# Centred values, a bonus that PSUM adds up, and elementwise work handed from VectorE to GpSimd in a two-layer attention and RWKV kernel

## The chip, the cores and the metric

The kernel runs on all 8 cores of one Trainium2 chip. Every core gets 8 of the 64 sequences and works on them alone. The metric is the device time of the slowest core in microseconds. The kernel before took 130.35 us (median of three runs, 130.16 to 131.35).

Five engines of a core matter: PE (TensorE, matrix products), DVE (VectorE), ACT (ScalarE), POOL (GpSimd) and SP, which only starts transfers. Each runs its own list of instructions in order, and waits at semaphores for the others. POOL can't read or write PSUM here: all its operands lie in SBUF.

## What is computed

Layer 0 is grouped-query attention of x (64 tokens, 256 features) over a context, with an output product, a residual and a layer norm. Layer 1 is an RWKV block. Cut to what the change touches:

```python
xn = _ln(x, ln1_w, ln1_b); sx = shifted xn - xn
x5 = xn[:, :, None] + sx[:, :, None] * (maa_stack + xxx)      # five mixes
r, k, v, g = products of x5 with Wr, Wk, Wv, Wg;  g = silu(g)
def step(s, rkvw):                       # 32 heads of 8 x 8, 64 time steps
    a = k_t[:, :, :, None] * v_t[:, :, None, :]
    out = einsum('bhk,bhkd->bhd', r_t, u * a + s)
    return (a + w_t[:, :, :, None] * s, out)
m = jnp.mean(a4, axis=-1, keepdims=True)                      # a4: out, 8 per head
var = jnp.mean((a4 - m) ** 2, axis=-1, keepdims=True)
att = ((a4 - m) * rsqrt(var + EPS)) * gn_w + gn_b
x = x + att * g @ Wo.T                                        # then a gated FFN
```

The state starts from s0, a part of the context. out is linear in v and s0 along the head's last axis d. So subtracting the mean over d from v and from s0 gives a4 - m at once.

## The kernel before

A core takes its 8 sequences as two groups i = 0, 1 of four (256 tokens, 512 columns in two feature halves). A tile m = 0, 1 is 128 tokens of a group. Each engine's program is a list of calls written out by hand, `name(i, m)` or `name(i, b, gp)`, and these lists alone set the order. On PE every matrix product goes through one helper (L275), transposes are L340 (`tr`), L375 (`tr1`) and L525 (`tr2`). A 32-bit matmul leaves two records in the trace, a transpose one.

The order of a group is this. Attention: `qk` (scores), `softmax` on DVE (maximum and subtraction), `expo` on ACT, `tr`, `pt_ev` (copy out of PSUM), `pv`, `rcpf`, `o_ev`, then `wo`, `residual0`, `spread0`, `ugf`, `x0f`, `spread1`, `normal1`, `tr1`, `xn1f`. Mixes: `w1mm`, a tanh made of exp, 1 + exp (`xxxp`, `xxgp` on DVE), logarithm and exp again (`xxxf`, `xxgf`), `w2mm`, and `mixes` or `mixb`, with `add_x0` (DVE, L713) and `add_x` (POOL, L1138 and L1140) for the sum with xn. Products: `dec1`, `v1mm`, `k1mm`, `r1mm`, `dec2`, `gmm`.

The recurrence: for pairs of state columns d = 0..3, PE repeats v over partitions (`vrep`), DVE makes k times v (`outer`, L729), scans over time (`scan`, L738, two instructions of 512 columns) and the result is multiplied by r (`receivep` on POOL, L1129; the last one, `receive(1,3)`, on DVE, L743). `acc` sums over a head's rows. Beside it runs the bonus u*k*r*v (`rk1f`, `rukmm`, `bonusf`). The gate g is made of `ge` (exp, ACT), `gatep` (1 + exp, DVE, helper line L683), `gatef` (logarithm and exp, ACT), `ggate` (DVE), `gatew` (ACT).

The end of a group: `attf` copies the sum to SBUF, `centerb` and `centerg` multiply bonus and sum by the centring matrix into one PSUM tile, `squareg`, `varg`, `rsqrtg` give the deviation, `xhgf` and `gate` (two operations, L756 and L758) the gated result, `wo1`, `res2`, `spread2`, `normal2`, `tr2`, `xn2f`, `shift2`, `mixk`, `mixr`, and the FFN `fkmm`, `frmm`, `kkf`, `fvmm`, `rgatep`, `rkf`, `outf` (L794), `store`.

Of the kernel before, what the change touches and what calls it, by code (L numbers as in the profile page):

```python
# [1236 lines left out]
```

## Time and profile before

| what | value |
|---|---|
| median of three runs | 130.35 us |
| the profiled execution | 130.75 us |
| its span on the slowest core (6) | 128.9 us, so 1.85 us lie around it |
| spans of the 8 cores | 127.1 to 128.9 us |
| busy: PE, DVE, ACT, POOL | 114.6, 98.8, 78.7, 49.1 us |
| chain that ended last | PE 48%, DVE 33%, issue 6%, DMA 5%, ACT 4% |

A busy PE is not a PE at its peak, since matmuls overlap. All times below are from the start of a core's span. A row of the timeline has start, duration, engine, line, operation, output and inputs, shapes, count, and in brackets the idle time before it with what ended it. Core 6 is shown where no other is named.

### The profile page before, as it was taken

The page shows a single profiled execution, that of the slowest core. Times are in us where ns is not written, and L with a number is a line of the kernel's source. Part 1 is how long each engine was busy: PE and PEld are TensorE (multiplying, and loading weights), DVE is VectorE, ACT ScalarE, POOL GpSimd, SP SyncE. Part 2 cuts the span into 40 slices and gives each one's busy share as a digit, 9 for nine tenths or more (in the row PEclk, how much of TensorE's full clock was granted, in tenths as well). Part 3 has the DMA queues.
Part 4 walks back from the last instruction along what each step waited for, and adds up shares of the span by engine and source line. Part 5 has one row for each costly group of instructions (what it writes and reads, how often), then busy time and mean ns, then how long its engine had stood idle before and what let it go on. Part 6 is the DMA issues. An engine that isn't in the chain of part 4 may idle for free.

```text
span 128.9 us, 2471 instructions; the slowest of 8 cores (127.1 to 128.9 us)
## 1 busy us (share of the span) xinstructions
PE 114.6 (89%) x898; PEld 72.5 (56%) x898; DVE 98.8 (77%) x197; ACT 78.7 (61%) x201; POOL 49.1 (38%) x52
## 2 busy tenths in 40 slices
PE   6949999999999999899999998999848499799990
PEld 5726534454666476668756665764215227487880
...
DMA packets 3484, 6.73 MB, mean 52 GB/s; under 512 B 1040, under 2 KB 1936, under 8 KB 3216
## 3 DMA queue, kind: packets, MB, share of 16 engines
...
q8 instruction: 7, 0.11, 0.4%
...
## 4 chain that ended last, share of the span: by engine, by line
PE 48%; DVE 33%; issue 6%; DMA 5%; ACT 4%; SPq 1%; DVEq 0%
PE bank L275 42%; DVE wide L738 11%; DMA w_sb<-w 5%; DVE wide L729 5%; PE bank L340 5%; DVE mid L706 3%; DVE stat L637 3%; DVE x L660 2%; DVE mid L665 1%; DVE mid L776 1%; DVE mid L789 1%; ACT wide L861 1%; DVE mid L794 1%; DVE stat L639 1%; DVE mid L654 1%
## 5 line engine op out<-in xcount | busy, mean ns | idle before, releaser
L275 PE MATMUL bank<-mid,w_sb 128*128 128x256 f32 (+3 forms) x160 | 27.7, 355 | 1.4 <-ACT mid L930 0.9
L275 PEld LDWEIGHTS bank<-mid,w_sb 128*128 128x128 f32 (+2 forms) x160 | 21.5, 183 | 7.1 <-issue 2.5
L1140 POOL TENSOR_TENSOR mid<-mid,xn 128x512 f32<-128x512 f32 x8 | 10.5, 1316 | 37.5 <-DVE mid L706 37.2
L738 DVE TENSOR_TENSOR_SCAN wide<-bank,wide 128x512 f32<-128x512 f32 x16 | 18.6, 1204 | 0.3
L1129 POOL TENSOR_TENSOR wide<-small,wide 128x1024 f32<-128x1024 f32 x7 | 16.3, 2353 | 0.0
L275 PE MATMUL bank<-wide 128*64 128x512 f32 x64 | 16.1, 610 | 0.0
L275 PE MATMUL bank<-w_sb,mid 128*128 128x256 f32 x48 | 12.2, 398 | 2.0 <-DVE mid L758 1.9
L275 PE MATMUL bank<-small,cst 32*128 32x512 f32 (+1 forms) x40 | 12.2, 589 | 1.7 <-DVE wide L729 1.4
L861 ACT COPY wide<-bank 128x512 f32<-128x512 f32 x16 | 9.2, 583 | 5.9 <-PE bank L340 5.8
L614 DVE TENSOR_REDUCE mx<-bank 128x8 f32<-128x512 f32 x16 | 11.0, 685 | 1.8 <-PE bank L275 1.6
L618 DVE TENSOR_TENSOR wide<-bank,mx 128x512 f32<-128x512 f32 x16 | 11.1, 691 | 1.1
L729 DVE TENSOR_TENSOR wide<-small,bank 128x1008 f32<-128x1008 f32 x8 | 9.5, 1184 | 2.5 <-PE bank L275 2.5
L275 PEld LDWEIGHTS bank<-w_sb,mid 128*128 128x128 f32 x48 | 8.8, 193 | 3.8 <-DVE mid L758 2.3
L340 PEld LDWEIGHTS bank<-cst,wide 128*128 128x128 f32 x64 | 6.8, 141 | 6.9 <-issue 3.4
L855 ACT ACTIVATE wide<-wide 128x512 f32<-128x512 f32 x16 | 9.6, 626 | 1.2 <-DVE wide L618 1.0
L340 PE MATMUL bank<-cst,wide 128*128 128x128 f32 x64 | 10.1, 283 | 0.0
L275 PE MATMUL bank<-wide,cst 128*32 128x128 f32 (+1 forms) x160 | 10.0, 369 | 0.0
L1064 POOL TENSOR_TENSOR wide<-small,cst 128x512 f32<-128x512 f32 x6 | 6.2, 1046 | 6.0 <-DMA cst<-consts 6.0
L275 PEld LDWEIGHTS bank<-small,cst 32*128 32x128 f32 (+1 forms) x40 | 4.1, 184 | 6.5 <-issue 3.6
L275 PE MATMUL bank<-small,w_sb 128*128 128x256 f32 (+1 forms) x24 | 5.9, 389 | 1.8 <-DMA w_sb<-w 1.8
L275 PEld LDWEIGHTS bank<-wide 128*64 128x64 f32 x64 | 3.5, 135 | 5.5 <-issue 3.8
L275 PEld LDWEIGHTS bank<-wide,cst 128*32 128x32 f32 x160 | 4.7, 115 | 3.3 <-issue 3.3
...
## 6 DMA issues: line engine op xcount, KB each, us to landing
...
```

What stands on the lines that cost most here:

```text
L275: return nc.tensor.matmul(out, lhsT, rhs, start=start, stop=stop, skip_group_check=True)
L340: last = nc.tensor.transpose(T[i]["bank"][2][:, p * P:(p + 1) * P], T[i]["prob"][b % 2][:, at:at + P], C["ident"])
L614: v.tensor_reduce(m, sc, AXX, ALU.max).then_inc(S["mx"], 1)
L618: v.tensor_tensor(t["prob"][b % 2][:, gp * GROUP:(gp + 1) * GROUP].rearrange("p (k s) -> p k s", k=KV), sc, m.unsqueeze(2).broadcast_to([P ...
L637: v.bn_stats(stats(T[i], k, m), tile(src, m)).then_inc(S[done], 1)
L729: v.tensor_tensor(columns(T[i]["a"], d)[:, :, :, 1:L], for_both_columns(T[i]["k1"])[:, :, :, 0:L - 1], columns(T[i]["vrep"][:, :], 0)[:, : ...
L738: v.tensor_tensor_scan(column(T[i]["a"], j), T[i]["bank"][0][:, :], column(T[i]["a"], j), 0.0, ALU.mult, ALU.add).then_inc(S["s"], 1)
L855: s.activation(probs, probs, ACT.Exp).then_inc(S["exp"], 1)
L861: s.copy(T[i]["probT"][b % 2][:, gp * GROUP:(gp + 1) * GROUP], T[i]["bank"][2][:, :]).then_inc(S["pt_ev"], 1)
L1064: g.tensor_tensor(T[i]["kbd"][:, b * GROUP:(b + 1) * GROUP].rearrange("p (k s) -> p k s", k=KV), T[i]["kT"][:, b * L:(b + 1) * L].unsqueez ...
L1129: g.tensor_tensor(a, for_both_columns(T[i]["r1"]), a, ALU.mult).then_inc(S["rsp"], 1)
L1140: g.tensor_tensor(seqs(T[i]["mix"][n]), seqs(T[i]["mix"][n]), now(T[i]["xn1"][:, :]), ALU.add)\
```

## The change

Values are centred ahead of time. `wvv` is loaded untransposed, `centerw` (PE, four 128x128 matmuls) multiplies it by `center8`, and `wcf` (ACT) copies it back, so v comes out centred; `meanf` and the new `restf` (POOL) take the mean from s0. `bonusf` writes the bonus back into its PSUM bank, and `acc` adds onto it. With that `attf`, `centerb`, `centerg` and the tiles att and bonus go (four ACT copies, eight 128x256 matmuls); `squareg` and `xhgf` read the sum in PSUM.

From DVE to POOL go: both `gatep`, the mix sum of group 1 (`add_x1`), the second half of `gate` for group 0 (`gateb`), and three of four output additions (`outp`). All lists are written in another order.

```diff
+            def centerw(i):
+                pe.wait_ge(S["w1a_in"], 16)
+                pe.wait_ge(S["cst2_in"], 16)
+                pe.wait_ge(S["q_ev2"], 4)
+                for c in range(2):
+                    for h in range(2):
+                        last = mm(T[1]["bank"][3][:, c * E + h * P:c * E + (h + 1) * P], Wc("wvv", h, c * P), C["center8"])
+                last.then_inc(S["wc_mm"], 1)
...
-                    last = mm(two(T[i]["bank"][1][:, :])[:, c, :], s8u[:, c * P:(c + 1) * P], half(T[i]["rk1"], c))
+                    last = mm(two(T[i]["bank"][1][:, :])[:, c, :], s8u[:, c * P:(c + 1) * P], half(T[i]["rk1"], c),
+                              c == 0, True)
...
-                              T[i]["a"][:, n * CM:(n + 1) * CM], q == 0, q == 1)
+                              T[i]["a"][:, n * CM:(n + 1) * CM], False, q == 1)
...
-                v.tensor_tensor(T[i]["bonus"], T[i]["bank"][1][:, :], T[i]["v1"], ALU.mult).then_inc(S["bonus"], 1)
+                v.tensor_tensor(T[i]["bank"][1][:, :], T[i]["bank"][1][:, :], T[i]["v1"], ALU.mult).then_inc(S["bonus"], 1)
...
-                act.wait_ge(S["cen_mm"], 2 * i + m + 1)
-                s.activation(tile(T[i]["sq2"], m), of_bank(T[i], 3, m), ACT.Square).then_inc(S["sqg"], 1)
+                s.activation(two(tile(T[i]["sq2"], m)), of_tile(T[i]["bank"][1][:, :], m), ACT.Square).then_inc(S["sqg"], 1)
...
+            def outp(i, m):
+                pool.wait_ge(S["rk"], 2 * i + m + 1)
+                g.tensor_tensor(tile(T[i]["res"], m), tile(T[i]["rr"], m), tile(T[i]["x2"], m), ALU.add)\
+                    .then_inc(S["outp"], 1)
+            def gateb(i, m):
+                pool.wait_ge(S["yg0"], 2 * i + m + 1)
+                y = tile(T[i]["xhg"], m)
+                g.tensor_tensor(two(y), two(y), of_tile(T[i]["ggb"], m), ALU.add).then_inc(S["ygp"], 1)
+            def gatep(i):
+                pool.wait_ge(S["ge"], i + 1)
+                g.tensor_scalar(T[i]["gg"], T[i]["gg"], 1.0, LN_MAX, ALU.add, ALU.min).then_inc(S["ge1"], 1)
+            def add_x1(i):
+                n = MIXES[0]
+                pool.wait_ge(S["mix"], 2 * MIX_DVE * i + 2)
+                g.tensor_tensor(seqs(T[i]["mix"][n]), seqs(T[i]["mix"][n]), now(T[i]["xn1"][:, :]), ALU.add)\
+                    .then_inc(S["xvp"], 1)
...
-          "wvv": rows(L1["Wv"].T[:, v_order]), "wg": rows(L1["Wg"].T[:, v_order]), "woo": rows(L1["Wo"].T[v_order]), "fr": rows(L1["ffn_Wr"].T),
+          "wvv": rows(L1["Wv"][v_order]), "wg": rows(L1["Wg"].T[:, v_order]), "woo": rows(L1["Wo"].T[v_order]), "fr": rows(L1["ffn_Wr"].T),
```

DVE from the last pairs of group 1's recurrence to the end of group 0's, before. wide1 is group 1's state, bank4 its decay, mid0 what belongs to group 0's end; L749 is `xhgf`, L756 and L758 are `gate`, L683 is `gatep`.

```order
L729 TENSOR_TENSOR wide1<-small1,bank6 128x16x63
L683 TENSOR_SCALAR small1<-small1 128x512
L738 SCALAR_TENSOR_TENSOR wide1<-bank4,wide1 128x512 x2
L729 TENSOR_TENSOR wide1<-small1,bank6 128x16x63
L718 TENSOR_TENSOR small1<-small1,bank5 128x512
L738 SCALAR_TENSOR_TENSOR wide1<-bank4,wide1 128x512 x2
L749 TENSOR_TENSOR mid0<-bank2,small0 128x256
L756 TENSOR_TENSOR mid0<-mid0 128x256
L758 TENSOR_TENSOR mid0<-mid0 128x256
L723 TENSOR_TENSOR small1<-bank5,small1 128x512
L743 TENSOR_TENSOR wide1<-small1,wide1 128x1024
```

The same place of the change (`xhgf` is L753, `gate` L760, `bonusf` L727, `res2` L767, `receive` L747).

```order
L733 TENSOR_TENSOR wide1<-small1,bank6 128x16x63
L753 TENSOR_TENSOR mid0<-bank1,small0 128x256
L742 SCALAR_TENSOR_TENSOR wide1<-bank4,wide1 128x512 x2
L722 TENSOR_TENSOR small1<-small1,bank5 128x512
L733 TENSOR_TENSOR wide1<-small1,bank6 128x16x63
L760 TENSOR_TENSOR mid0<-mid0 128x256
L742 SCALAR_TENSOR_TENSOR wide1<-bank4,wide1 128x512 x2
L727 TENSOR_TENSOR bank5<-bank5,small1 128x512
L767 TENSOR_TENSOR mid0<-bank2,x0_0 128x256
L747 TENSOR_TENSOR wide1<-small1,wide1 128x1024
```

`gatep(1)` is gone from DVE, `xhgf(0, 0)` and the first half of `gate(0, 0)` now stand among the scans, and `res2(0, 0)` stands ahead of `receive(1, 3)`.

POOL of the change from the last mix of group 0 to the end. L1162 is `receivep`, L1150 `gatep`, L1168 `add_x1`, L1178 and L1180 `add_x`, L1155 `rk1f`, L1146 `gateb`, L1140 `outp`.

```order
L1162 TENSOR_TENSOR wide<-small,wide 128x1024 [waits s_s,s_r1]
L1150 TENSOR_SCALAR small<-small 128x512 [waits s_ge]
L1168 TENSOR_TENSOR mid<-mid,xn_1 128x512 [waits s_mix]
L1105 TENSOR_TENSOR wide<-restr,s0m 128x64 [waits s_x0,s_s0]
L1180 TENSOR_TENSOR mid<-mid,xn_1 128x512 [waits s_mix] x2
...
L1162 TENSOR_TENSOR wide<-small,wide 128x1024 [waits s_s] x3
L1162 TENSOR_TENSOR wide<-small,wide 128x1024 [waits s_s,s_r1]
L1150 TENSOR_SCALAR small<-small 128x512 [waits s_ge]
L1155 TENSOR_TENSOR small<-small 128x512 [waits s_r1,s_k1]
L1162 TENSOR_TENSOR wide<-small,wide 128x1024 [waits s_s]
L1146 TENSOR_TENSOR mid<-mid 128x256 [waits s_yg0]
L1162 TENSOR_TENSOR wide<-small,wide 128x1024 [waits s_s]
```

Before, POOL ran all `add_x` of group 1, then five `receivep`, `rk1f` and two `receivep` with nothing between; now `receivep(0, 0)` and `gatep(0)` stand ahead of group 1's mixes, `gatep(1)` in the middle, and `gateb(0, 0)` ahead of the last `receivep`.

PE around the output product of attention (L279 with w_sb,small is `wo`, L344 is `tr`), in the change:

```order
L279 MATMUL bank<-w_sb,small 128x256 x2
L344 MATMUL bank<-cst,wide 128x128 x4
L279 MATMUL bank<-cst,w_sb 128x128 x4
L279 MATMUL bank<-w_sb,small 128x256 x2
L344 MATMUL bank<-cst,wide 128x128 x4
```

Before, `wo(0, 0)` and `wo(0, 1)` followed each other; now `tr(1, 1, 0)` and `centerw` (the row with cst,w_sb) stand between them.

## Rows read from the trace of the kernel before

**Rows 1.** The cores: span, mean granted TensorE clock.
```profile
core 1: 128.6 us, clock 0.987
...
core 5: 127.7 us, clock 1.000
core 6: 128.9 us, clock 0.987
```
**Rows 2.** Busy time by stretch: us, each engine's busy us, PEclk, DMA share, GB/s.
```profile
30.00:45.00 15.00, 14.85 (x161) 8.65 (x160) 12.07 (x30) 11.41 (x30) 0.00 (x0) 1.00 0.01 2
...
90.00:100.00 10.00, 7.01 (x35) 3.01 (x36) 9.87 (x11) 3.76 (x10) 10.00 (x5) 1.00 0.00 1
100.00:110.00 10.00, 8.07 (x38) 4.19 (x37) 7.73 (x17) 4.13 (x13) 0.76 (x2) 0.83 0.00 1
```
**Rows 3.** The chain that ended last: start, us, what.
```profile
64.09 8.48 PE bank L275 x68
```
**Rows 4.** Timeline of PE in the attention: one `qk`, four `qk`.
```profile
16.17 1.03 PE L275 MATMUL bank<-wide 128*64 128x512 f32 x4
...
23.51 3.65 PE L275 MATMUL bank<-wide 128*64 128x512 f32 x16
```
**Rows 5.** Timeline of PE: both `wo`, the start of `w1mm(0)`, one `fkmm`.
```profile
37.36 1.89 PE L275 MATMUL bank<-w_sb,small 128*128 128x256 f32 x8
...
46.24 1.13 PE L275 MATMUL bank<-xn,w_sb 128*128 128x256 f32 x4
...
122.14 1.05 PE L275 MATMUL bank<-mid,w_sb 128*128 128x128 f32 x8
```
**Rows 6.** Timelines of DVE (`decp(0)`) and of POOL (`add_x(0, 3)`).
```profile
57.34 1.19 DVE L683 TENSOR_SCALAR mid<-mid 128x128 f32<-128x128 f32 x1
...
57.18 1.26 POOL L1138 TENSOR_TENSOR mid<-mid 128x512 f32<-128x512 f32 x1
```
**Rows 7.** Timeline of DVE from `gatep(0)` to the start of group 0's end.
```profile
72.17 0.43 DVE L683 TENSOR_SCALAR small<-small 128x512 f32<-128x512 f32 x1 [0.36 <-ACT small L996]
72.60 1.66 DVE L706 SCALAR_TENSOR_TENSOR mid<-bank,vec_sb,mid 128x256 f32<-128x256 f32 x4
74.17 0.68 DVE L713 TENSOR_TENSOR mid<-mid,xn 128x512 f32<-128x512 f32 x1
...
94.19 0.66 DVE L683 TENSOR_SCALAR small<-small 128x512 f32<-128x512 f32 x1
94.77 2.33 DVE L738 TENSOR_TENSOR_SCAN wide<-bank,wide 128x512 f32<-128x512 f32 x2
...
100.95 0.39 DVE L749 TENSOR_TENSOR mid<-bank,small 128x256 f32<-128x256 f32 x1
...
102.36 0.69 DVE L723 TENSOR_TENSOR small<-bank,small 128x512 f32<-128x512 f32 x1
```
**Rows 8.** Timeline of POOL: one `add_x`, five `receivep`.
```profile
76.84 1.18 POOL L1140 TENSOR_TENSOR mid<-mid,xn 128x512 f32<-128x512 f32 x1 [0.94 <-DVE mid L706]
...
82.95 11.61 POOL L1129 TENSOR_TENSOR wide<-small,wide 128x1024 f32<-128x1024 f32 x5
```
**Rows 9.** Timeline of PE: `acc(0)`, `wo1(0, 0)`, `acc(1)`.
```profile
91.81 1.92 PE L275 MATMUL bank<-wide,cst 128*32 128x512 f32 x16
...
102.39 1.60 PE L275 MATMUL bank<-w_sb,mid 128*128 128x256 f32 x4 [1.93 <-DVE mid L758]
103.92 3.09 PE L275 MATMUL bank<-wide,cst 128*32 128x512 f32 x16
```
**Rows 10.** Timeline of DVE of core 5: `scan(1, 3)`, `mixk(1, 1)`, the last `outf`.
```profile
98.97 2.33 DVE L738 TENSOR_TENSOR_SCAN wide<-bank,wide 128x512 f32<-128x512 f32 x2
...
120.12 0.61 DVE L776 SCALAR_TENSOR_TENSOR mid<-mid,vec_sb,xn 128x128 f32<-128x128 f32 x2
...
125.10 0.43 DVE L794 TENSOR_TENSOR mid<-mid 128x256 f32<-128x256 f32 x1
```
**Rows 11.** Timeline of DVE, core 6: the last `outf`.
```profile
126.34 0.42 DVE L794 TENSOR_TENSOR mid<-mid 128x256 f32<-128x256 f32 x1
```

More of the change, by code:

```diff
@@ L570, in _ @@
             w2mm(1, 3); w2mm(1, 4); v1mm(1); vrep(0, 3); dec1(1); k1mm(1); r1mm(1); dec2(1); vrep(1, 0)
-            rukmm(0); gmm(1); vrep(1, 1); centerb(0, 0); centerb(0, 1); vrep(1, 2); acc(0, 0); acc(0, 1)
-            vrep(1, 3); centerg(0, 0); centerg(0, 1); varg(0, 0); rukmm(1); varg(0, 1); wo1(0, 0); acc(1, 0)
-            acc(1, 1); centerb(1, 0); wo1(0, 1); centerg(1, 0); tr2(0, 0); centerb(1, 1); centerg(1, 1)
-            varg(1, 0); varg(1, 1); tr2(0, 1); fkmm(0, 0); wo1(1, 0); wo1(1, 1); fvmm(0, 0); frmm(0, 0)
@@ L575, in _ @@
-            tr2(1, 0); frmm(0, 1); tr2(1, 1); fkmm(0, 1); fkmm(1, 0); frmm(1, 0); frmm(1, 1); fkmm(1, 1)
-            fvmm(0, 1); fvmm(1, 0); fvmm(1, 1)
+            rukmm(0); gmm(1); vrep(1, 1); acc(0, 0); acc(0, 1); vrep(1, 2); vrep(1, 3); varg(0, 0); rukmm(1)
+            varg(0, 1); wo1(0, 0); acc(1, 0); acc(1, 1); tr2(0, 0); varg(1, 0); wo1(0, 1); varg(1, 1)
+            fkmm(0, 0); wo1(1, 0); wo1(1, 1); tr2(0, 1); fvmm(0, 0); frmm(0, 0); tr2(1, 0); frmm(0, 1)
+            tr2(1, 1); fkmm(0, 1); frmm(1, 0); fkmm(1, 0); fkmm(1, 1); frmm(1, 1); fvmm(0, 1); fvmm(1, 0)
@@ L578, in _ @@
+            fvmm(1, 1)
         @block.vector
@@ L815, in _ @@
-            gatep(0); mixes(1, 0); mixes(1, 1); add_x0(1); outer(0, 2); mixes(1, 2); scan(0, 1); outer(0, 3)
-            decp(1); scan(0, 2); ggate(0); scan(0, 3); outer(1, 0); bonusf(0); scan(1, 0); outer(1, 1)
-            scan(1, 1); outer(1, 2); gatep(1); scan(1, 2); outer(1, 3); ggate(1); scan(1, 3); xhgf(0, 0)
-            gate(0, 0); bonusf(1); receive(1, 3); xhgf(0, 1); res2(0, 0); gate(0, 1); spread2(0, 0)
-            normal2(0, 0); res2(0, 1); spread2(0, 1); xhgf(1, 0); shift2(0, 0); mixk(0, 0); mixr(0, 0)
@@ L820, in _ @@
-            normal2(0, 1); xhgf(1, 1); gate(1, 0); gate(1, 1); shift2(0, 1); res2(1, 0); spread2(1, 0)
-            res2(1, 1); spread2(1, 1); normal2(1, 0); mixr(0, 1); mixk(0, 1); normal2(1, 1); shift2(1, 0)
-            mixk(1, 0); rgatep(0, 0); rgatep(0, 1); mixr(1, 0); shift2(1, 1); mixr(1, 1); rkf(0, 0); mixk(1, 1)
-            outf(0, 0); rgatep(1, 0); rgatep(1, 1); rkf(0, 1); outf(0, 1); rkf(1, 0); outf(1, 0); rkf(1, 1)
-            outf(1, 1)
+            k_ev(0); kbdf(0, 0); k_ev(1); v_ev(0); v_ev(1); softmax(0, 0, 0); softmax(0, 0, 1)
@@ new lines, in _ @@
+            softmax(1, 3, 1); o_ev(1, 1); xxxp(0); xxgp(0); o_ev(1, 2); shift1(0); mixes(0, 0); mixes(0, 1)
+            o_ev(1, 3); mixes(0, 2); add_x0(0); residual0(1, 0); spread0(1, 0); decp(0); residual0(1, 1)
+            spread0(1, 1); ugf(1, 0); ugf(1, 1); x0f(1, 0); x0f(1, 1); spread1(1, 0); spread1(1, 1)
+            normal1(1, 0); normal1(1, 1); outer(0, 0); scan(0, 0); xxgp(1); xxxp(1); outer(0, 1); shift1(1)
+            mixes(1, 0); mixes(1, 1); mixes(1, 2); outer(0, 2); scan(0, 1); scan(0, 2); decp(1); outer(0, 3)
@@ new lines, in _ @@
+            ggate(0); scan(0, 3); outer(1, 0); bonusf(0); scan(1, 0); outer(1, 1); scan(1, 1); outer(1, 2)
+            xhgf(0, 0); scan(1, 2); ggate(1); outer(1, 3); gate(0, 0); scan(1, 3); bonusf(1); res2(0, 0)
+            receive(1, 3); spread2(0, 0); xhgf(0, 1); normal2(0, 0); gate(0, 1); xhgf(1, 0); xhgf(1, 1)
+            shift2(0, 0); mixk(0, 0); res2(0, 1); gate(1, 0); spread2(0, 1); gate(1, 1); res2(1, 0)
+            normal2(0, 1); spread2(1, 0); mixr(0, 0); res2(1, 1); normal2(1, 0); spread2(1, 1); shift2(0, 1)
```

156 lines of the change are left out of this document (83 added, 73 removed).

## The prediction

> **What bounds the kernel now.** I read the cores first. In the profiled execution the slowest core is 6, and it and core 1 are about 1 us longer than the rest [rows 1]. Then the busy time by stretch. Up to about 66 us PE has hardly a gap: 14.85 of 15 us are busy in the attention [rows 2]. The chain of waits agrees, and at 64.09 it holds PE for 8.48 us on end [rows 3]. From 72.60 on it is DVE: 9.87 of 10 us busy between 90 and 100, PE only 7.01, while POOL is full too (10.00) [rows 2]. So the recurrence is DVE's, with POOL just behind. After the last scan (98.71 plus its length on core 6, 101.0) comes the end of both groups and the FFN, 25.7 us to the last output addition at 126.76 [rows 7, 11], where DVE and PE hand work to each other.
>
> One fact matters for every comparison. On core 5 the same stretch goes from 101.30 to 125.53, which is 24.2 us [rows 10]. The 1.5 us come from TensorE's clock. PE is idle for 1.93 us before `wo1(0, 0)`, then the granted clock in 100 to 110 is 0.83 of full speed on core 6, a mix of the two levels 1.2 and 2.4 GHz, and `acc(1)` takes 3.09 us where `acc(0)` took 1.92 [rows 2, 9]. Core 5 kept 1.000 throughout [rows 1]. I compare like with like: the changed kernel has a PE gap at the same place, so I expect some core of eight to pay the same.
>
> **The change, part by part.** All differences are against core 6's times; a plus is later.
>
> *Attention, up to wo(0, 0): +0.4.* The work is the same, the order isn't. One `qk` among other work takes 1.03 us, in a run of four 0.91 [rows 4]. The old order has 4 lone ones before `wo`, the new one 7: 3 x 0.12 = 0.36. PE has no gap to hide it [rows 2]. Against that, `v_ev` and the first `softmax` come about 0.3 us sooner behind `k_proj`. Since PE bounds, that gives nothing. Bounds: -0.3 to +0.7.
>
> *centerw: +1.3.* Four 128x128 matmuls are the 8 records of one `fkmm`, 1.05 us [rows 5]. They stand ahead of `wo(0, 1)`, in the stretch from `wo(0, 0)` (37.36) to `w1mm(0)` (46.24) [rows 5], where PE is full. `tr(1, 1, 0)` is also ahead of `wo(0, 1)` now, so tile 1's residual, two norms and transpose start 1.65 us later relative to tile 0, and `tr(1, 2, 1)`, once a filler ahead of `tr1(0, 1)`, follows it. 1.05 is the least if PE stays full; I add 0.2 for a new gap at `tr1`. Nothing is lower than 0 only if the waits for the norms had hidden it, which is a rival. `wcf`, one copy on ACT, stands there too. Together +1.65 at `w1mm(0)`.
>
> *From w1mm(0) to the first mixes of group 1 (72.60): back to +1.1.* Behind `w1mm(0)` PE waits for the tanh chain and the mixes, and has gaps to catch up in; `o_ev(1, 3)` now stands ahead of `mixes(0, 2)`, so `wo(1, 0)` loses less than the rest. What limits the catch-up is POOL's neighbour effect: `decp(0)` is a 128x128 operation and took 1.19 us, ending just when POOL's `add_x` did (57.18 + 1.26 = 58.44) [rows 6]. POOL is busy there in the new order as well. `gatep(0)` leaves DVE just ahead of the mixes (0.43, [rows 7]), but `mixes(1, 0)` then waits for `w2mm(1, 0)`, which is behind `gmm(0)` and `vrep(0, 2)` on PE. I count nothing for that removal. Bounds at 72.60: 0 to +2.0.
>
> *The recurrence on DVE: -0.4.* Out go `add_x1`, whose place is 74.17 to 74.77, 0.60, and `gatep(1)`, 94.19 to 94.77, 0.58 [rows 7]. In come `xhgf(0, 0)` and the first half of `gate(0, 0)`: 0.39 and 0.42 as three operations fill 100.95 to 102.36 [rows 7]. So -1.18 + 0.78 = -0.40, and the last scan ends 0.7 us later than before. What hides the rest on POOL: I price `gatep` there like an `add_x`, 1.18 [rows 8], the nearest row of 128x512; between a third of it (one input, no contention) and the 2.32 of a `receivep` (11.61 / 5) [rows 8]. On POOL two `gatep`, `add_x1`, and the small sums of s0 come to about 4.3 us in its full stretch (3 x 1.18 and 0.8), and `receivep(0, 0)` moves out of it into a gap. By my count `outer(1, 0)` has 0.8 us to spare over `vrep(1, 0)`, and `ggate(1)` has 2.3 us over the chain `receivep(0, 3)`, `acc(0)`, `squareg`, `ge(1)`, `gatep(1)`, `gatef(1)`. `gateb(0, 0)` holds back `receivep(1, 2)` until about 102.6, and `acc(1)` needs it only after `receive(1, 3)` at 103.9.
>
> *The end: -1.45.* On core 5 DVE is nearly full from the last scan (101.30) to `mixk(1, 1)` (120.12 + 0.53) [rows 10]. Out go `xhgf(0, 0)` and both halves of `gate(0, 0)`, 1.41 with their gaps (100.95 to 102.36) [rows 7], the second half of `gate(0, 1)` and `outf(0, 0)`, 0.8 together: -2.2. At the very end PE takes some back. In the old order `mixk(1, 1)` came last and one `fkmm` and three `fvmm` followed; now `fkmm(1, 0)`, `fkmm(1, 1)`, `frmm(1, 1)` and three `fvmm` are still to do, 0.75 us more: -1.45. The centring matmuls and `attf` copies, taken out, count in this: they are what lets `squareg` follow `acc` directly, but the wait they remove is in DVE's shadow. The last addition stays on DVE; the other three on POOL end earlier than it, and with their stores are hidden. If PE's backlog is absent, it is -2.2.
>
> The sum: +0.4 + 1.25 - 0.55 - 0.4 - 1.45 = -0.75. The profiled execution, 130.75, would become 130.0. It stands 0.4 above the median of 130.35, so the forecast is **129.6 us**.
>
> *A rule against it.* The row of `decp(0)` shows a DVE operation held until POOL's ended [rows 6]. The Trainium skill, page "SBUF — State Buffer", section "SBUF: two separate sides", has the reason: DVE and GpSimd share a port pair as an exclusive lock, taken by 2-port modes, or by a DVE operation with two SBUF inputs against a GpSimd one that reads. By that rule work given to POOL is not free for DVE. This case's trace agrees, 1.19 us at `decp(0)`. In my sum it costs nothing more, since `receivep(1, 2)` ends before `receive(1, 3)` begins; where it doesn't, it is the third rival.
>
> **The rivals.**
> *The clock stays up in the end.* The new PE gaps lie elsewhere (after `vrep(1, 3)`, ahead of `rukmm(1)`), and a low clock at 92 to 100 us costs little, as only 7.01 of 10 us are used [rows 2]. Then no core pays the 1.5 us: 128.1. For it: in the profiled execution only cores 1 and 6 paid. Against: PE still idles about 1.3 us ahead of `acc(1)`.
> *centerw is hidden.* If the chain through norms and ACT, not PE, sets `w1mm(0)`, the 1.25 us vanish: 128.3. For it: the chain of waits runs over DVE and ACT there for a while. Against: PE's 14.85 of 15 us.
> *POOL too late by a little.* `receivep(1, 2)`, behind `gateb(0, 0)`, still runs when DVE reaches `receive(1, 3)`, or `vrep(1, 0)` comes after `outer(1, 0)` is due. Each needs POOL 1 us later than counted and then costs about 0.8: 130.4.
> *POOL becomes the bound, slower.* The place is `gatep(1)`: DVE's `ggate(1)` waits for it and holds back `outer(1, 3)` and `scan(1, 3)`. If a `gatep` costs p on POOL, the end comes 2 x (p - 1.18) - 2.3 later. It decides from p = 2.7, where the gain is gone; at p = 3.5 it is 129.6 + 2.3 = 131.9. No row shows a GpSimd operation with one input and two steps of arithmetic. For it: POOL is full from 80 to 100. Against: two steps of 1.18 after one another would make only 2.4.
>
> **How the numbers follow.** Forecast 0.48, its own range 128.8 to 130.4. Clock stays up 0.17, centerw hidden 0.11, POOL late by a little 0.12, POOL the bound 0.12. The range 127.9 to 131.2 leaves out the worse half of the slower rival and the combination of the two faster ones. About 1% is what a measurement tells from no change, so faster means below 129.05, slower above 131.65. Faster: 0.17 + 0.11 + 0.10 of the forecast's own range = 0.38. Slower: 0.12 and 0.01 of the rest. Same: 0.49.
>
> **What would show it.** In the new profile: `w1mm(0)` at about 47.9 and `mixes(1, 0)` at about 73.7 for the early loss; the last scan's end at about 101.7; the stretch from there to the last addition 24.3 us on a core with a low clock in it, 22.8 on one without; `gatep` on POOL near 1.2; no idle time of DVE ahead of `ggate(1)`, `xhgf(0, 0)`, `gate(0, 0)`. The prediction is wrong if the scans end before 100.7, or if DVE waits for POOL anywhere between 75 and 100.

## The result and the profile after

The changed kernel takes **129.29 us** (median of four runs, 129.18 to 129.66), the kernel before 130.62 us beside it. The ratio is 0.989, with a 95% interval of 0.985 to 0.994. A second set, timed with the last experiments, gave 129.07 against 130.92, ratio 0.989 (0.986 to 0.992). With every kernel here some executions have one half of the chip at a lower clock than the other and take some per cent longer; the ratios leave these out, the medians hold all, and where too few others are left no ratio is given. The forecast was 129.6, the range 127.9 to 131.2. The profiled execution took 129.26 us, its span on the slowest core, again core 6, is 127.4 us.

The page of the changed kernel:

```profile
PE 113.1 (89%) x890; PEld 72.4 (57%) x890; DVE 96.9 (76%) x190; ACT 78.4 (61%) x198; POOL 59.7 (47%) x68
...
PEclk9999999999999999999999999999997569999999
...
PE 45%; DVE 33%; issue 9%; DMA 6%; ACT 5%; SPq 1%; DVEq 0%
```

Its cores, to set beside [rows 1]:

```profile
core 1: 127.3 us, clock 0.973
...
core 5: 127.0 us, clock 0.973
core 6: 127.4 us, clock 0.973
```

DVE lost 1.9 us of busy time, POOL gained 10.6. The cores differ by 0.7 us, where they differed by 1.8 before, and all show the same clock, lower than any of before. By stretch (span of time, length, busy us of PE, PEld, DVE, ACT, POOL, then the granted clock):

```profile
30.00:45.00 15.00, 15.00 (x165) 8.87 (x161) 11.87 (x28) 10.82 (x30) 0.53 (x3) 1.00 0.01 2
90.00:100.00 10.00, 6.39 (x33) 2.18 (x30) 9.87 (x11) 3.30 (x7) 9.06 (x5) 0.87 0.00 1
100.00:110.00 10.00, 8.87 (x41) 5.00 (x40) 8.84 (x19) 5.78 (x15) 3.93 (x4) 0.79 0.00 1
```

Against [rows 2] the bounds are the same: PE in the attention, DVE in the recurrence. The low clock begins earlier, 0.87 before 100 us where it was 1.00.

**Stage by stage.** I took the same marks from the timelines of all eight cores: the first `qk`, `wo(0, 0)` and `w1mm(0)` on PE, then on DVE the starts of `outer(0, 0)`, `mixes(1, 0)` and `outer(1, 0)`, the end of the last scan and the end of the last addition. Inside one kernel nearly all these distances agree to 0.02 us between cores (not the first, which is 0.25 longer on cores 1 and 4 of the changed kernel, and not the tail), while the start of the first `qk` moves by 0.7 to 1.2 us from core to core. So a stage can be read to a few hundredths although the whole time can't.

| stage | before | after | difference | predicted |
|---|---|---|---|---|
| first `qk` to `wo(0, 0)` | 21.20 | 21.48 | +0.28 | +0.4 |
| to `w1mm(0)` | 8.87 | 9.57 | +0.70 | +1.25 |
| to `outer(0, 0)` | 19.89 | 19.60 | -0.29 | |
| to `mixes(1, 0)` | 6.47 | 6.83 | +0.36 | both: -0.55 |
| to `outer(1, 0)` | 12.99 | 13.17 | +0.18 | |
| to the last scan's end | 15.45 | 15.56 | +0.11 | both: -0.4 |
| tail, PE's clock up | 24.23 | 21.86 | -2.37 | -1.45 |
| tail, low clock in it | 25.73 | 22.47 | -3.26 | -1.45 |

The 21.86 is from the experiment that kept the clock up (below), as the changed kernel itself had on most cores a tail of 22.47 (22.15 on the shortest). The sum is +1.34 up to the last scan and -2.37 with the clock up, or -3.26 where before had its low clock. On core 6 that is -1.92, and its first `qk` started 0.15 later, which gives the 1.74 us between the ends of the last additions, 126.76 and 125.02.

### The profile page after: what moved, and what is told of

It is laid out like the page before. It is cut to its first block, busy times and chain, and to the rows that moved or that the text cites. A ratio compares the mean times of both kernels' runs of the same rounds, so it can differ in the third digit from the quotient of the medians.

```text
span 127.4 us, 2459 instructions; the slowest of 8 cores (126.7 to 127.4 us)
## 1 busy us (share of the span) xinstructions
PE 113.1 (89%) x890; PEld 72.4 (57%) x890; DVE 96.9 (76%) x190; ACT 78.4 (61%) x198; POOL 59.7 (47%) x68
## 4 chain that ended last, share of the span: by engine, by line
PE 45%; DVE 33%; issue 9%; DMA 6%; ACT 5%; SPq 1%; DVEq 0%
PE bank L279 37%; DVE wide L742 9%; PE bank L344 6%; DMA w_sb<-w 6%; DVE wide L733 5%; DVE stat L644 3%; DVE mid L710 2%; DVE mid L672 1%; DVE mid L781 1%; DVE mid L684 1%; DVE mid L690 1%; ACT stat L881 1%; ACT wide L866 1%; DVE wide L747 1%; DVE x L667 1%
## 5 line engine op out<-in xcount | busy, mean ns | idle before, releaser
L279 PE MATMUL bank<-mid,w_sb 128*128 128x256 f32 (+3 forms) x160 | 27.9, 356 | 2.5 <-ACT mid L935 0.8
L279 PEld LDWEIGHTS bank<-mid,w_sb 128*128 128x128 f32 (+2 forms) x160 | 21.6, 184 | 8.3 <-issue 2.8
L1180 POOL TENSOR_TENSOR mid<-mid,xn 128x512 f32<-128x512 f32 x8 | 9.8, 1237 | 25.3 <-DVE mid L710 24.9
L1162 POOL TENSOR_TENSOR wide<-small,wide 128x1024 f32<-128x1024 f32 x7 | 16.4, 2365 | 1.3 <-DVE wide L742 1.3
L279 PE MATMUL bank<-wide 128*64 128x512 f32 x64 | 16.5, 610 | 0.0
L279 PE MATMUL bank<-w_sb,mid 128*128 128x256 f32 x48 | 13.0, 411 | 1.1 <-DVE mid L781 0.6
L344 PEld LDWEIGHTS bank<-cst,wide 128*128 128x128 f32 x64 | 6.8, 141 | 7.9 <-ACT wide L860 4.1
L279 PEld LDWEIGHTS bank<-w_sb,mid 128*128 128x128 f32 x48 | 9.2, 202 | 3.4 <-DVE mid L781 0.8
L279 PE MATMUL bank<-small,cst 32*128 32x512 f32 x32 | 9.0, 640 | 2.1 <-DVE wide L733 2.1
L344 PE MATMUL bank<-cst,wide 128*128 128x128 f32 x64 | 10.4, 286 | 0.0
L279 PE MATMUL bank<-wide,cst 128*32 128x128 f32 (+1 forms) x160 | 9.3, 346 | 0.5 <-DVE wide L747 0.5
L1140 POOL TENSOR_TENSOR mid<-mid 128x256 f32<-128x256 f32 x3 | 2.2, 728 | 14.2 <-DVE mid L794 14.1
L279 PE MATMUL bank<-small,w_sb 128*128 128x256 f32 (+1 forms) x24 | 6.1, 389 | 1.4 <-DMA w_sb<-w 1.4
L279 PE MATMUL bank<-w_sb,small 128*64 128x64 f32 (+1 forms) x80 | 6.9, 259 | 0.0
L279 PEld LDWEIGHTS bank<-wide 128*64 128x64 f32 x64 | 3.9, 135 | 4.8 <-issue 3.8
```

What stands on the lines that cost most here:

```text
L279: return nc.tensor.matmul(out, lhsT, rhs, start=start, stop=stop, skip_group_check=True)
L344: last = nc.tensor.transpose(T[i]["bank"][2][:, p * P:(p + 1) * P], T[i]["prob"][b % 2][:, at:at + P], C["ident"])
L1162: g.tensor_tensor(a, for_both_columns(T[i]["r1"]), a, ALU.mult).then_inc(S["rsp"], 1)
L1180: g.tensor_tensor(seqs(T[i]["mix"][n]), seqs(T[i]["mix"][n]), now(T[i]["xn1"][:, :]), ALU.add)\
```

## The experiments

All were timed in five rounds beside the kernel before. Each recorded expectation stands ahead of its result. They follow three readings of the new trace: where DVE waits for POOL, where the clock is low, and what the centring costs at the start.

### The gate's addition: POOL or DVE

In the changed kernel, DVE and POOL around `receivep(0, 0)` and `gatep(0)` (L1162, L1150; L684 is `shift1(1)`, L690 `decp(1)`), first DVE:

```profile
71.96 1.74 DVE L684 TENSOR_TENSOR mid<-xn 128x512 f32<-128x512 f32 x1
...
81.75 1.23 DVE L690 TENSOR_SCALAR mid<-mid 128x128 f32<-128x128 f32 x1
```

Then POOL:

```profile
70.79 2.36 POOL L1162 TENSOR_TENSOR wide<-small,wide 128x1024 f32<-128x1024 f32 x1 [1.31 <-DVE wide L742]
73.12 2.36 POOL L1150 TENSOR_SCALAR small<-small 128x512 f32<-128x512 f32 x1
...
81.62 1.26 POOL L1178 TENSOR_TENSOR mid<-mid 128x512 f32<-128x512 f32 x1
...
93.86 1.92 POOL L1150 TENSOR_SCALAR small<-small 128x512 f32<-128x512 f32 x1 [0.27 <-ACT small L1005]
```

`shift1(1)` ends at 73.70, 0.55 after `receivep(0, 0)` at 73.15; free, it takes 0.69. It was held until then, and after it `gatep(0)` took 0.44 more than `gatep(1)`. `decp(1)` ends 0.1 after `add_x` does; the same operation for group 0, `decp(0)`, took 0.20 in this kernel, so 1.03 of its 1.23 us is holding. And a `gatep` costs 1.92 us on POOL, not 1.18. The Trainium skill, page "GPSIMD Engine Reference", section "4.1 Engine selection", calls GpSimd about twice as slow as VectorE for two inputs and near line rate for one input. This case's rows differ: one input with two steps of arithmetic is slower (1.92) than two inputs with one step (1.26 for the `add_x` above), and the measurement decides.

**Both `gatep` back on DVE:**

```diff
-            mixes(1, 0); mixes(1, 1); mixes(1, 2); outer(0, 2); scan(0, 1); scan(0, 2); decp(1); outer(0, 3)
+            gatep(0); mixes(1, 0); mixes(1, 1); mixes(1, 2); outer(0, 2); scan(0, 1); scan(0, 2); decp(1); outer(0, 3)
...
-            xhgf(0, 0); scan(1, 2); ggate(1); outer(1, 3); gate(0, 0); scan(1, 3); bonusf(1); res2(0, 0)
+            xhgf(0, 0); gatep(1); scan(1, 2); ggate(1); outer(1, 3); gate(0, 0); scan(1, 3); bonusf(1); res2(0, 0)
...
-            rk1f(0); e0f(1); meanf(1); add_x(0, 4); receivep(0, 0); gatep(0); add_x1(1); restf(1); add_x(1, 1)
+            rk1f(0); e0f(1); meanf(1); add_x(0, 4); receivep(0, 0); add_x1(1); restf(1); add_x(1, 1)
...
-            receivep(1, 0); gatep(1); rk1f(1); receivep(1, 1); gateb(0, 0); receivep(1, 2); gateb(0, 1)
+            receivep(1, 0); rk1f(1); receivep(1, 1); gateb(0, 0); receivep(1, 2); gateb(0, 1)
```

> The changed kernel with both gatep back on DVE (gatep(0) ahead of mixes(1, 0), gatep(1) ahead of scan(1, 2)). Theory A, POOL's price of 2.36 and 1.92 us for them lies in POOL's slack and moving them relieved DVE by 0.43 and 0.6: DVE's last scan ends 0.5 to 1.0 later than 102.55, and the time rises by about 0.7, to 130.0. Rival B, POOL's 4.3 us hold back v1mm(1), vrep(1, 0) and with them DVE: then POOL is free earlier, v1mm(1) begins at about 75.7 in place of 76.72, and the time falls to 128.9 or stays.

129.86 us, ratio 0.994 (0.992 to 0.996). Theory A holds: the move to POOL pays, by 0.57 us in the medians. The stages of this kernel say how: to `mixes(1, 0)` 6.99 instead of 6.83, to `outer(1, 0)` 12.49 instead of 13.17, to the last scan 16.94 instead of 15.56, together +0.86. So `gatep(0)` was better on DVE, by 0.52: there it costs 0.41, and without its 2.36 us on POOL the `add_x` that `decp(1)` is held behind ends 0.7 sooner, so that `decp(1)` takes 0.52. `gatep(1)` was much worse, by 1.38. Its rows on DVE, and what POOL did (core 4):

```profile
95.61 1.46 DVE L690 TENSOR_SCALAR small<-small 128x512 f32<-128x512 f32 x1
```
```profile
94.42 2.36 POOL L1161 TENSOR_TENSOR wide<-small,wide 128x1024 f32<-128x1024 f32 x1
```

It ends 0.29 after `receivep` does and costs 1.46 us, 1.05 more than `gatep(0)` in the same kernel; the kernel before had 0.66 [rows 7] in another place. So most of what this run lost is the hold that its order brought on. Whether the move of `gatep(1)` would still pay against a place on DVE without a hold wasn't tried: -0.52 and a price of 0.41 would nearly cancel, by an estimate from these rows.

**`gatep` on POOL as one addition of ones** (the clamp of 1 + exp at a maximum is left out):

```diff
-                g.tensor_scalar(T[i]["gg"], T[i]["gg"], 1.0, LN_MAX, ALU.add, ALU.min).then_inc(S["ge1"], 1)
+                g.tensor_tensor(T[i]["gg"], T[i]["gg"], ones[:, :].broadcast_to([P, CM]), ALU.add).then_inc(S["ge1"], 1)
```

> The changed kernel with gatep on POOL as one tensor_tensor addition of ones in place of a tensor_scalar with addition and minimum (the clamp at 2^62 is left out). Theory A: its price falls from 2.36 and 1.92 us to 1.3 us, but that time lay in POOL's slack, since DVE reached outer(1, 0) and ggate(1) without waiting: the time stays within 0.3 us of the changed kernel's 129.3. Rival B, POOL is the hidden bound: v1mm(1) and vrep(1, 0) come 1 us earlier and the end 0.5 us or more.

128.51 us, ratio 0.984 (0.980 to 0.989): the time of rival B, though not by its mechanism. On POOL, then on DVE (core 7):

```profile
73.06 1.48 POOL L1150 TENSOR_TENSOR small<-small,ones 128x512 f32<-128x512 f32 x1
...
93.11 1.04 POOL L1150 TENSOR_TENSOR small<-small,ones 128x512 f32<-128x512 f32 x1 [0.28 <-ACT small L1005]
```
```profile
81.69 0.53 DVE L690 TENSOR_SCALAR mid<-mid 128x128 f32<-128x128 f32 x1
```

The two operations take 0.88 us less each, so the same `add_x` on POOL ends earlier against DVE, and `decp(1)`, still held for 0.33, takes 0.53 instead of 1.23. `mixes(1, 0)` to the last scan is 28.06 instead of 28.74: those 0.68 us are the longer hold and nothing else, since the other rows of DVE in this stage follow each other as in the changed kernel, to 0.02 us. With it, the stage is 0.38 shorter than before, which is what the prediction had (-0.40).

**`shift1(1)` one step earlier**, ahead of `outer(0, 0)`, where POOL isn't in a `receivep`:

```diff
-            normal1(1, 0); normal1(1, 1); outer(0, 0); scan(0, 0); xxgp(1); xxxp(1); outer(0, 1); shift1(1)
+            normal1(1, 0); normal1(1, 1); shift1(1); outer(0, 0); scan(0, 0); xxgp(1); xxxp(1); outer(0, 1)
```

> The changed kernel with shift1(1) on DVE moved ahead of outer(0, 0), into DVE's wait for vrep(0, 0). Theory A, the 1.74 us that it took behind outer(0, 1) are 0.68 of work and 1.06 of being held until POOL's receivep(0, 0) ended: early it takes 0.68 in idle time, mixes(1, 0) begins about 0.8 us sooner than 73.80 (then held by w2mm(1, 0)), and the last scan ends 0.7 sooner; but vrep(1, 0), which ended at 86.86 just as DVE came, may keep 0.4 of that. Time 128.8. Rival B, DVE then waits for PE at mixes(1, 0) or outer(1, 0) for all of it: 129.2 or more.

128.73 us, ratio 0.986 (0.982 to 0.991). DVE of this kernel, then POOL (core 4):

```profile
66.14 0.69 DVE L684 TENSOR_TENSOR mid<-xn 128x512 f32<-128x512 f32 x1 [1.54 <-ACT xn L902]
...
73.67 2.45 DVE L710 SCALAR_TENSOR_TENSOR mid<-bank,vec_sb,mid 128x256 f32<-128x256 f32 x6 [1.47 <-PE bank L279]
```
```profile
73.28 1.93 POOL L1150 TENSOR_SCALAR small<-small 128x512 f32<-128x512 f32 x1
```

It takes 0.69 and `gatep(0)` 1.93 where it had 2.36: the hold worked both ways. The gain is 0.29 at `mixes(1, 0)` (6.54 instead of 6.83) and 0.15 more at `outer(1, 0)`, not the whole 1.05 of the hold, since the mixes now wait 1.47 for PE, which sets them. The time is the 128.8 of theory A, but its 0.8 us at `mixes(1, 0)` isn't there.

**Both together:**

> Both edits together: shift1(1) ahead of outer(0, 0), and gatep on POOL as one addition. Theory A: the chain gatep(0), add_x1(1), v1mm(1), k1mm(1), r1mm(1), vrep(1, 0) is 1 us shorter too, so DVE keeps all of the 0.8 us: 128.5. Rival B: the same time as with the first edit alone, within 0.15 us.

128.29 us, ratio 0.982 (0.978 to 0.987), nearer to theory A than to the 128.73 of the first edit alone. `mixes(1, 0)` at 6.54 and the scans at 28.06 behind it: 0.97 us less than after, where the two alone gave 0.68 and 0.43. `gatep` again lacks its clamp.

### The low clock

PE of the changed kernel (a number in brackets is idle time before):

```profile
95.74 1.13 PE L279 MATMUL bank<-small,cst 32*128 32x512 f32 x4 [2.13 <-DVE wide L733]
...
98.99 2.05 PE L279 MATMUL bank<-small,s8u 128*128 128x256 f32 x4 [1.48 <-DVE small L722]
...
101.68 1.92 PE L279 MATMUL bank<-w_sb,mid 128*128 128x256 f32 x4
103.53 1.36 PE L279 MATMUL bank<-wide,cst 128*32 128x512 f32 x8
105.34 1.06 PE L279 MATMUL bank<-wide,cst 128*32 128x512 f32 x8 [0.45 <-DVE wide L747]
```

`rukmm(1)` takes 2.05 where 1.10 is usual, `wo1(0, 0)` 1.92 against 1.13, and `acc(1)` is mostly back at full clock; before it was `acc(1)` that paid, 3.09 [rows 9]. The granted clock in steps of 5 us, same columns as above:

```profile
95.00:100.00 5.00, 2.78 (x9) 1.46 (x10) 5.00 (x7) 2.15 (x4) 4.33 (x3) 0.74 0.01 2
100.00:105.00 5.00, 4.89 (x17) 2.55 (x15) 4.50 (x6) 2.60 (x6) 3.04 (x2) 0.58 0.00 2
105.00:110.00 5.00, 3.98 (x24) 2.46 (x25) 4.34 (x14) 3.19 (x9) 0.89 (x2) 1.00 0.00 0
```

0.26 of 5 us and 0.42 of 5 us are missing, so about 6.8 us ran at 1.2 GHz instead of 2.4. Of the kernel before, six of eight cores had such a stretch, about half as long: on four it lay between 96 and 101 us, and only on cores 1 and 6 did it fall on `acc(1)`.

**PE kept busy in the two gaps** by 7 matmuls whose result nobody reads:

```diff
-            rukmm(0); gmm(1); vrep(1, 1); acc(0, 0); acc(0, 1); vrep(1, 2); vrep(1, 3); varg(0, 0); rukmm(1)
+            rukmm(0); gmm(1); vrep(1, 1); acc(0, 0); acc(0, 1); vrep(1, 2); hot(4); vrep(1, 3); varg(0, 0); hot(3); rukmm(1)
```

> The changed kernel with seven matmuls of no use (128x256, into a bank of group 0 that nobody reads) in PE's two gaps of 2.1 and 1.5 us ahead of vrep(1, 3) and rukmm(1). Theory A, the low clock from 97 to 104 us follows those gaps and costs what res2(0, 0) waits (0.5 us) and what acc(1) is late: with the gaps filled the granted clock stays at 1.0 there, wo1(0, 0) takes 1.1 us in place of 1.92, and the time falls by 0.6 to 1.0 us, to 128.5. Rival B, the clock falls whatever PE does there, or the wait lies in DVE's queue anyway: time within 0.2 us of 129.3.

128.41 us, ratio 0.983 (0.979 to 0.987), theory A. The clock is 1.000 on core 2, the slowest, and at least 0.996 on the others. Its PE and DVE:

```profile
95.83 1.13 PE L279 MATMUL bank<-small,cst 32*128 32x512 f32 x4 [0.20 <-DVE wide L738]
...
99.08 1.10 PE L279 MATMUL bank<-small,s8u 128*128 128x256 f32 x4 [0.20 <-DVE small L727]
...
101.23 1.13 PE L279 MATMUL bank<-w_sb,mid 128*128 128x256 f32 x4 [0.63 <-POOL mid L1151]
```
```profile
103.13 0.41 DVE L772 TENSOR_TENSOR mid<-bank,x 128x256 f32<-128x256 f32 x1
```

`res2(0, 0)` no longer waits for `wo1(0, 0)`, and the tail is 21.86 on every core. So the low clock costs the changed kernel 0.6 us by the stages, 0.9 by the medians. The Trainium skill, page "TensorE: Matmul & The Clock Gate", section "Part 1: The HAM clock gate", says that throttling is the default state and activity releases it; the trace agrees: where useless work fills the gaps the clock stays at 1.000.

**The kernel before with its gap filled** ahead of `wo1(0, 0)`:

```diff
-            vrep(1, 3); centerg(0, 0); centerg(0, 1); varg(0, 0); rukmm(1); varg(0, 1); wo1(0, 0); acc(1, 0)
+            vrep(1, 3); centerg(0, 0); centerg(0, 1); varg(0, 0); rukmm(1); varg(0, 1); hot(4); wo1(0, 0); acc(1, 0)
```

> The kernel before with four matmuls of no use in PE's gap of 1.93 us ahead of wo1(0, 0). Theory A: the two of eight cores that had the low clock between 102 and 107 us set the kernel's time with 1.5 us; with the gap filled they end with the others, at a span of 127.6, and the time falls by 1.0 to 1.3 us, to 129.3, so the change would have gained nothing against such a kernel. Rival B: the low clock comes from the gaps at 92 to 99 us and is only late on those cores; then it still falls there, and the time stays at 130.4 to 130.6.

129.75 us, ratio 0.994 (0.991 to 0.996). Its `acc(1)`, on core 1:

```profile
103.81 1.95 PE L275 MATMUL bank<-wide,cst 128*32 128x512 f32 x16
```

Theory A is right in that no core has the low clock at `acc(1)` any more. On cores 3, 4 and 5 (0.983 to 0.986) it still fell between 96 and 101 us, with tails of 24.37 to 24.58 instead of 24.24, so it isn't quite out. The kernel before thus lost about 0.85 us to the low clock at `acc(1)` (0.65% of 130.6). With it out of both, the change is worth 129.75 - 128.41 = 1.34 us by the medians, 1.03 by the stages, and not nothing, as the expectation had it.

### The centring alone

**The changed kernel without `centerw` and `wcf`** (values stay uncentred, so this part of the computation is left out). It was timed twice; the rows are from the second set.

```diff
-            pv(0, 3); qk(1, 2, 1); tr(1, 0, 1); wo(0, 0); tr(1, 1, 0); centerw(0); wo(0, 1); tr(1, 1, 1)
+            pv(0, 3); qk(1, 2, 1); tr(1, 0, 1); wo(0, 0); tr(1, 1, 0); wo(0, 1); tr(1, 1, 1)
...
-            pt_ev(1, 1, 0); rsqrt0(0, 0); wcf(0); pt_ev(1, 1, 1); rsqrt0(0, 1); expo(1, 2, 1); rcpf(1, 0)
+            pt_ev(1, 1, 0); rsqrt0(0, 0); pt_ev(1, 1, 1); rsqrt0(0, 1); expo(1, 2, 1); rcpf(1, 0)
```

> The changed kernel without centerw and wcf: the values' weights stay as loaded, so v isn't centred and the output differs. Theory A, centerw stands on the path of a full PE: w1mm(0) begins about 1.1 us earlier than the changed kernel's 47.38 (at 46.3), and about 0.8 of that is left at the first mixes of group 1 (73.80 becomes 73.0) and at the end: 129.3 becomes 128.5. Rival B, centerw is hidden and the 1.1 us come from the new order of transposes and softmax: w1mm(0) stays at 47.2 or later, and the time within 0.2 us of 129.3.

> The changed kernel without centerw and wcf (values are not centred, so the output differs), a second time, for its trace. Theory A, PE is full in the attention and centerw's four matmuls are on the path: w1mm(0) at 46.5 instead of 47.4, mixes(1, 0) at 73.3 instead of 73.8, time 0.4 us under the changed kernel's. Rival B, the norms and copies set w1mm(0), and centerw is hidden: w1mm(0) within 0.2 us of 47.4 and the same time as the changed kernel.

128.89 us (ratio 0.986, 0.982 to 0.990), and again 128.87 (0.988, 0.985 to 0.992), against 129.07 for the changed kernel in the same set. Here the trace decides what the medians can't. PE of the second set, core 2:

```profile
42.13 1.94 PE L279 MATMUL bank<-wide 128*64 128x512 f32 x8
44.49 0.44 PE L379 MATMUL bank<-cst,mid 128*128 128x128 f32 x2 [0.41 <-DVE mid L670]
45.20 0.44 PE L379 MATMUL bank<-cst,mid 128*128 128x128 f32 x2 [0.27 <-DVE mid L670]
```

With `centerw` PE does 1.06 us of it and then runs both `tr1` without a wait:

```profile
39.19 1.06 PE L279 MATMUL bank<-cst,w_sb 128*128 128x128 f32 x8
...
43.08 1.94 PE L279 MATMUL bank<-wide 128*64 128x512 f32 x8
44.95 0.99 PE L381 MATMUL bank<-cst,mid 128*128 128x128 f32 x4
```

Without it PE waits 0.68 us for the layer norm (L670 is `normal1`) instead. `wo(0, 0)` to `w1mm(0)` is 9.41 instead of 9.57, so taking `centerw` out of this order gives back 0.16 us. That is rival B of that run's expectation, within its 0.2. The new order without `centerw` is thus 0.54 longer than the old (8.87), with waits in it that `centerw` fills.

**The kernel before with the centring alone**: old order, all of the elementwise work left on DVE.

```diff
-            qk(1, 2, 0); pv(0, 3); qk(1, 2, 1); tr(1, 0, 1); wo(0, 0); wo(0, 1); tr(1, 1, 0); qk(1, 3, 0)
+            qk(1, 2, 0); pv(0, 3); qk(1, 2, 1); tr(1, 0, 1); wo(0, 0); wo(0, 1); tr(1, 1, 0); centerw(0); qk(1, 3, 0)
...
-            rukmm(0); gmm(1); vrep(1, 1); centerb(0, 0); centerb(0, 1); vrep(1, 2); acc(0, 0); acc(0, 1)
-            vrep(1, 3); centerg(0, 0); centerg(0, 1); varg(0, 0); rukmm(1); varg(0, 1); wo1(0, 0); acc(1, 0)
+            rukmm(0); gmm(1); vrep(1, 1); vrep(1, 2); acc(0, 0); acc(0, 1)
+            vrep(1, 3); varg(0, 0); rukmm(1); varg(0, 1); wo1(0, 0); acc(1, 0)
```

> The kernel before with the centring part alone, on the old order of all lists: centerw behind tr(1, 1, 0), wcf on ACT, meanf and the new restf on POOL, the bonus in PSUM, no attf, centerb, centerg; gatep, add_x0, gate and all output additions stay on DVE. Theory A, the gain of the change lies in taking group 0's end out of the last scan's shadow and work off DVE, and the centring alone pays 1.0 us for centerw against 0.5 to 1.0 us that the shorter chain acc, squareg, varg brings: 130.2 to 131.0. Rival B, the shorter chain is what brings the gain: 129.4 or less.

132.89 us, ratio 1.020 (1.012 to 1.029; the medians give 1.016): slower than either theory had it, and even its shortest execution (131.53, the profiled one) is longer than the longest of the kernel before beside it (131.47). To `w1mm(0)` it loses 0.57 (9.44): in the old order the same four matmuls, again with `wcf`, cost much more than the 0.16 above. The scans are as before, and the tail is 24.11 us on three cores but 25.5 to 25.7 on the other five. PE there, core 7:

```profile
39.87 1.06 PE L276 MATMUL bank<-cst,w_sb 128*128 128x128 f32 x8
...
91.67 1.13 PE L276 MATMUL bank<-small,cst 32*128 32x512 f32 x4 [1.83 <-DVE wide L733]
...
103.30 2.07 PE L276 MATMUL bank<-w_sb,mid 128*128 128x256 f32 x4 [0.56 <-DVE mid L762]
105.31 3.08 PE L276 MATMUL bank<-wide,cst 128*32 128x512 f32 x16
```

The gap ahead of `vrep(1, 2)` was 0.81 before, when `centerb` stood there; now it is 1.83, and `acc(1)` runs at half clock on four cores (0, 3, 5 and 7). Core 2 had its low clock at 111.8 us instead. In the other executions the mean clock of a core went down to 0.916, where the profiled one has 0.960 at the least, so they lost more to it than these rows show. With the clock up, centring alone is 0.57 - 0.12 = 0.45 us slower by the stages.

**The same with PE's gaps filled** by 10 useless matmuls:

```diff
-            rukmm(0); gmm(1); vrep(1, 1); vrep(1, 2); acc(0, 0); acc(0, 1)
-            vrep(1, 3); varg(0, 0); rukmm(1); varg(0, 1); wo1(0, 0); acc(1, 0)
+            rukmm(0); gmm(1); vrep(1, 1); hot(3); vrep(1, 2); acc(0, 0); acc(0, 1)
+            hot(1); vrep(1, 3); hot(2); varg(0, 0); hot(3); rukmm(1); varg(0, 1); hot(1); wo1(0, 0); acc(1, 0)
```

> The kernel before with the centring alone (all elementwise work left on VectorE, the old order of the lists), which lost 2 us and more, now with 10 useless matmuls in PE's gaps from vrep(1, 2) to wo1(0, 0). Theory A, that loss was mostly the low clock that its larger PE gaps brought on ahead of acc(1) and wo1(0, 0): clock 1.0 on all cores, about 130.9 us, ratio near 1.003. Rival B, it was the order (centerw ahead of w1mm(0), squareg and the bonus in PSUM) whatever the clock: 132.4 or more, ratio 1.013 or more.

Six executions took 131.2 to 134.1 us and give no ratio, and neither theory's number is borne out. The profiled one, 131.84 us, shows why. The clock is 1.00 up to 110 us on every core, and the low stretch comes later, on core 2 here:

```profile
100.00:110.00 10.00, 7.38 (x38) 4.08 (x38) 9.09 (x19) 4.80 (x15) 1.90 (x2) 1.00 0.01 2
110.00:115.00 5.00, 3.44 (x14) 3.17 (x15) 3.65 (x12) 3.13 (x8) 0.00 (x0) 0.67 0.00 0
```

PE had idled 1.99 us just before, ahead of `tr2(0, 1)` at 111.56, waiting for a norm. The tail is 24.11 on cores 0 and 1, where the clock stayed up, and 25.4 to 25.7 on the six others. On cores 2, 3, 6 and 7 the low clock began between 110 and 112 us; on cores 4 and 5 the granted clock stood instead at 0.81 from 115.5 us to the end, and no run here shows what brought that on. On four cores, then, filling one set of gaps moved the low clock to the next gap. How much of the centring's loss in its timed runs is this low clock therefore stays partly open: on the cores without it the stages say +0.45 us, on those with it +2.

### The changed kernel again, and all three edits

> The changed kernel, unchanged, beside the others of this set. Theory A: its gain of 1.1% is real and comes again, ratio 0.985 to 0.993. Rival B: it came from how often the kernel before has its low clock ahead of acc(1), so the ratio moves toward 1.0 (over 0.995) here.

129.07 us, ratio 0.989 (0.986 to 0.992). The gain comes again.

The three edits that gained, put together (`shift1(1)` early, `gatep` as one addition, the useless matmuls):

> The changed kernel with all three edits that gained alone: shift1(1) ahead of outer(0, 0) (it was held behind receivep(0, 0)), gatep as an addition of ones without the clamp at 88, and 7 useless matmuls in PE's two gaps ahead of vrep(1, 3) and rukmm(1). Theory A, the three costs are separate places of one path (lock at shift1 and decp 1.0 us, low clock 0.9 us): the gains add up, ratio near 0.976, about 127.6 us. Rival B, the two shares overlap, because with DVE earlier the gaps of PE are other ones, or with the clock up the last part is bound by PE whatever DVE does: no better than the better of the two, 128.3.

**127.62 us, ratio 0.978 (0.973 to 0.984)**, the best of all, as theory A had it. The stages add up: 6.54 to `mixes(1, 0)`, 28.06 to the last scan, 21.86 to the end, 1.58 us less than after. Its only change of what is computed is the clamp that `gatep` lacks.

## Why the prediction was right, and where its steps weren't

The number was right, 129.6 against 129.29, but in part by luck: several terms were off, and they cancelled. In the fall of the time the miss is larger, 0.75 forecast and 1.33 measured (130.62 to 129.29); the forecast started from a median of 130.35.

- **Attention.** +0.28 for +0.4. No row shows where the missing 0.12 went.
- **`centerw`.** The term was +1.25 and the stage shows +0.70. `centerw` put into the old order costs 0.57, the new order without it 0.54, and both together only 0.70, since `centerw` fills the 0.68 us for which the new order alone leaves PE waiting ahead of `tr1`. In this order the rival "centerw is hidden" is therefore nearer the mechanism than the forecast, which added up delays that cover each other. I took a stretch in which PE is full 14.85 of 15 us as proof that added PE work shows in full. It isn't: a chain from `wo` over the norms to `tr1` is almost as long, and in the new order without `centerw` it is the longer one.
- **Catch-up to `mixes(1, 0)`.** The term was -0.55, the trace shows +0.07. The part I argued from did happen, but gave little: `decp(0)` took 0.20 where it had 1.19 [rows 6], and then the two `ugf` of group 1 (L661) were held in its place, until the next `add_x` ended at 60.80: 1.88 us for two operations, where the two `x0f` of the same shape behind them (L667) take 0.87 (rows below). Of the -0.29 to `outer(0, 0)`, 0.24 had come before that (`w1mm(0)` to the first residual of group 1 is 9.83 instead of 10.07). Then `shift1(1)` ran into `receivep(0, 0)`, which the change had moved there; of the +0.36 behind it, 0.29 went when it was moved. The first two misses cancel: `mixes(1, 0)` came at 73.80, predicted 73.7.
- **The recurrence.** The term was -0.40 and the trace shows +0.30. The missed step is `gatep` on POOL, mis-sized: 1.92 and 2.36 instead of 1.18. Not POOL's fullness cost the time, as the third and fourth rival had it, but DVE's `decp(1)`, held 0.68 us longer than with the cheaper `gatep` (1.23 in place of 0.53; 0.58 before). I had noted that rule and then put its price at zero. With a `gatep` of 1.04 the stage came out at -0.38. The prediction named a wait of DVE for POOL between 75 and 100 us as a sign that it is wrong: at `decp(1)`, 81.75, this sign is there, and the last scan ended at 102.55, not 101.7.
- **`gatep(0)` off DVE at no gain.** On DVE itself 0.16 us were there; nearly right. But on POOL the operation cost 0.68 at `decp(1)`, so that it would have been 0.52 better left on DVE.
- **The tail.** The term was -1.45. With the clock up it is -2.37: up to the last mix of the FFN DVE is 2.74 us shorter (19.43 to 16.69), behind it PE's backlog takes back 0.37 (4.80 to 5.17), not 0.75. Of the 2.74, 2.1 are `xhgf(0, 0)` and `gate(0, 0)` (1.41), the second half of `gate(0, 1)` (0.34) and `rkf(0, 0)` (0.34), which now stands behind the last mix; `outf(0, 0)`, which the prediction counted here, stood behind the last mix already. Another 0.4 is less idle time (0.91 instead of 1.34), and for the rest I can't give a row.
- **The clock.** The forecast had the 1.5 us at `acc(1)` on some core again. The low clock came, on all eight cores and for about twice as long, but earlier, where the scans hide it, and costs 0.61. So the rival "the clock stays up in the end" was right on `acc(1)` and wrong on the clock. In the slowest core 0.89 us of the gain is this, not saved work.

The third rival's mechanism, `receive(1, 3)` or `outer(1, 0)` waiting for POOL, didn't occur. The one new wait of DVE there, 0.50 us at `res2(0, 0)`, is for PE at low clock:

```profile
103.64 0.42 DVE L767 TENSOR_TENSOR mid<-bank,x 128x256 f32<-128x256 f32 x1 [0.50 <-PE bank L279]
```

`decp(0)`, `ugf` and `x0f` of the changed kernel on DVE, and the `add_x` on POOL that holds the first `ugf`:

```profile
58.21 0.20 DVE L690 TENSOR_SCALAR mid<-mid 128x128 f32<-128x128 f32 x1
...
59.68 1.88 DVE L661 SCALAR_TENSOR_TENSOR mid<-mid,stat,rowv_sb 128x256 f32<-128x256 f32 x2
...
61.48 0.87 DVE L667 SCALAR_TENSOR_TENSOR x<-mid,stat,rowv_sb 128x256 f32<-128x256 f32 x2
```
```profile
59.63 1.17 POOL L1180 TENSOR_TENSOR mid<-mid,xn 128x512 f32<-128x512 f32 x1
```
